# Band attention: one 32-bit product of exponentials and values in place of three 16-bit ones

### Which function is being tuned?

```python
...
        scores = jnp.einsum('bhnqd,bhnkd->bhnqk', qb, k_ctx) * scale
...
        scores = jnp.where(mask[None, None], scores, jnp.finfo(scores.dtype).min)
        probs = jax.nn.softmax(scores, axis=-1)
        out = jnp.einsum('bhnqk,bhnkd->bhnqd', probs, v_ctx)
...
    x = x + _L0_attn_a_ref(_layernorm(x, axis=-1), ...)
    x = x + _L0_ffn_ref(_layernorm(x, axis=-1), ...)
    x = x + _L0_attn_b_ref(_layernorm(x, axis=-1), ...)
    x = x + _L0_ffn_ref(_layernorm(x, axis=-1), ...)
```

### Which lines change?

The transposed exponentials are copied once, in 32 bit: ScalarE copies the first half of a window and VectorE the second. The values are kept as 32-bit numbers, so that a pair of heads takes one 32-bit matmul where it took three 16-bit ones. In the projection the split of v (a copy by ScalarE, a subtraction by GpSimd) goes, and VectorE's addition of the bias writes `V` itself.

```diff
@@ band_project, gpsimd
-                    pool.wait_ge(v_hi, c + 1)
-                    nc.gpsimd.tensor_tensor(
-                        V[:, ds(c * 8, 8), 1, :, 0:DA], v32[:].rearrange("p w (h d) -> p w h d", d=DA),
-                        V[:, ds(c * 8, 8), 0, :, 0:DA], ALU.subtract).then_inc(v_lo, 1)
@@ band_project, scalar
-                    act.wait_ge(v_biased, 1 + c + 1)
-                    nc.scalar.activation(V[:, ds(c * 8, 8), 0, :, 0:DA], v32[:].rearrange("p w (h d) -> p w h d", d=DA),
-                                         ACT.Copy).then_inc(v_hi, 1)
@@ band_project, vector
-                    dve.wait_ge(v_lo, 1 + c)
-                    nc.vector.tensor_tensor(v32[:], psV[:], bvb[:, None, :].broadcast_to([P, 8, D]),
+                    nc.vector.tensor_tensor(V[:, ds(c * 8, 8), :, 0:DA], psV[:].rearrange("p w (h d) -> p w h d", d=DA),
+                                            bvb[:].rearrange("p (h d) -> p h d", d=DA)[:, None].broadcast_to([P, 8, HA, DA]),
                                             ALU.add).then_inc(v_biased, 1)
@@ band_attend
-        Th, Tl = sb("Th", [P, 2, NP_, P], F16), sb("Tl", [P, 2, NP_, P], F16)
-        Vn = sb("Vn", [P, 2, 2, HA * VW], F16)
+        T_ = sb("T", [P, 2, NP_, P])
+        Vn = sb("Vn", [P, 2, HA * VW])
@@ scalar
-                def T_high(n, j, a):
-                    act.wait_ge(exp_transposed, 2 * n + a + 1)
-                    nc.scalar.activation(Th[:, j, 4 * a:4 * a + 4, :], psT[a][:], ACT.Copy).then_inc(T_hi, 1)
+                def copy_first(n, j):
+                    act.wait_ge(exp_transposed, 2 * n + 1)
+                    nc.scalar.activation(T_[:, j, 0:4, :], psT[0][:], ACT.Copy).then_inc(T_first, 1)
@@ vector
-                def T_low(n, j, a):
-                    dve.wait_ge(T_hi, 2 * n + a + 1)
-                    nc.vector.tensor_tensor(Tl[:, j, 4 * a:4 * a + 4, :], psT[a][:], Th[:, j, 4 * a:4 * a + 4, :],
-                                            ALU.subtract).then_inc(T_lo, 1)
+                def copy_second(n, j):
+                    dve.wait_ge(exp_transposed, 2 * n + 2)
+                    nc.vector.tensor_copy(T_[:, j, 4:8, :], psT[1][:]).then_inc(T_second, 1)
@@ tensor, values(n, j)
-                            o = pv[:, p, :, :]
-                            vh, vl = (Vn[:, j, part, 2 * p * VW:(2 * p + 2) * VW] for part in range(2))
-                            nc.tensor.matmul(o, Th[:, j, p, :], vh, start=True, stop=False)
-                            nc.tensor.matmul(o, Th[:, j, p, :], vl, start=False, stop=False)
-                            ins = nc.tensor.matmul(o, Tl[:, j, p, :], vh, start=False, stop=True)
+                            ins = nc.tensor.matmul(pv[:, p, :, :], T_[:, j, p, :], Vn[:, j, 2 * p * VW:(2 * p + 2) * VW],
+                                                   start=True, stop=True)
```

More of the change, by code:

```diff
@@ L177, in band_project @@
         t1, t2, rot = sb("t1", [P, CH]), sb("t2", [P, CH]), sb("rot", [P, 2, CH])
-        v32 = sb("v32", [P, 8, D])
         psX = ps("psX", [P, CH])
@@ L190, in band_project @@
         cos_part, rope_parts, rotated = sem("cos_part"), sem("rope_parts"), sem("rotated")
-        v_biased, v_hi, v_lo = sem("v_biased"), sem("v_hi"), sem("v_lo")
+        v_biased = sem("v_biased")
         xt = io["x"].rearrange("b (t p) d -> p (b t) d", p=P)
@@ L207, in _ @@
             def _(pool):
-                pool.sem_inc(v_lo, 1)
                 pool.sem_inc(qk_lo, 1)
@@ L228, in lows @@
                                                 qk[name, "h"][:, ds(c * CH, CH)], ALU.subtract).then_inc(qk_lo, 1)
-                    pool.wait_ge(v_hi, c + 1)
-                    nc.gpsimd.tensor_tensor(
-                        V[:, ds(c * 8, 8), 1, :, 0:DA], v32[:].rearrange("p w (h d) -> p w h d", d=DA),
-                        V[:, ds(c * 8, 8), 0, :, 0:DA], ALU.subtract).then_inc(v_lo, 1)
                 rstd_of(0, 0)
                 rstd_of(1, 1)
-                nc.gpsimd.memset(V[:, :, 0, :, DA], 1.0).then_inc(zeroed, 1)
-                nc.gpsimd.memset(V[:, :, 1, :, DA], 0.0).then_inc(zeroed, 1)
+                nc.gpsimd.memset(V[:, :, :, DA], 1.0).then_inc(zeroed, 1)
                 nc.gpsimd.memset(K4[:, :, 0:WIN], 0.0).then_inc(zeroed, 1)
@@ L423, in band_attend @@
         max_done, exps_done = sem("max_done"), sem("exps_done")
-        exp_transposed, T_hi, T_lo = sem("exp_transposed"), sem("T_hi"), sem("T_lo")
+        exp_transposed, T_first, T_second = sem("exp_transposed"), sem("T_first"), sem("T_second")
         v_copied, values_done = sem("v_copied"), sem("values_done")
@@ L461, in copy_v @@
                         pool.wait_ge(values_done, n - 1)
-                    nc.gpsimd.tensor_copy(Vn[:, j, None], V[:, ds(n, 1)].rearrange("p n c h w -> p n c (h w)")).then_inc(v_copied, 1)
+                    nc.gpsimd.tensor_copy(Vn[:, j, None], V[:, ds(n, 1)].rearrange("p n h w -> p n (h w)")).then_inc(v_copied, 1)
                 def tile(t, first=False):
@@ L501, in tile @@
                             act.wait_ge(values_done, n - 1)
[L502 to L507, removed]
+                        copy_first(n, j)
+                        if j == 0 and not (first or second):
+                            o_high(t - 2)
+                        if not (last and j == 1):
+                            exps(n + 1, 1 - j, 0)
+                            exps(n + 1, 1 - j, 1)
                 for a in range(2):
@@ L579, in tile @@
                             add(t - 2)
-                        T_low(n, j, 0)
                         if j == 0 and not (first or second):
                             split_o(t - 2)
-                        T_low(n, j, 1)
+                        copy_second(n, j)
                 shift_and_norm(0, 0, first=True, normalise=False)
@@ L618, in transposes @@
                         if not first:
-                            pe.wait_ge(T_lo, 2 * n - 1 + a)
+                            pe.wait_ge((T_first, T_second)[a], n)
                         for p in range(4):
@@ L628, in values @@
                     for a in range(2):
-                        pe.wait_ge(T_lo, 2 * n + a + 1)
+                        pe.wait_ge((T_first, T_second)[a], n + 1)
                         for p in range(4 * a, 4 * a + 4):
-                            o = pv[:, p, :, :]
-                            vh, vl = (Vn[:, j, part, 2 * p * VW:(2 * p + 2) * VW] for part in range(2))
-                            nc.tensor.matmul(o, Th[:, j, p, :], vh, start=True, stop=False)
-                            nc.tensor.matmul(o, Th[:, j, p, :], vl, start=False, stop=False)
-                            ins = nc.tensor.matmul(o, Tl[:, j, p, :], vh, start=False, stop=True)
+                            ins = nc.tensor.matmul(pv[:, p, :, :], T_[:, j, p, :], Vn[:, j, 2 * p * VW:(2 * p + 2) * VW],
+                                                   start=True, stop=True)
                     ins.then_inc(values_done, 1)
@@ L2102, in transformer_layer @@
             K4 = st.sb("K4", [P, 4, WIN + T], F16)
-            V = st.sb("V", [P, NB, 2, HA, VW], F16)
+            V = st.sb("V", [P, NB, HA, VW])
             qk = {(n, part): st.sb(f"{n}{part}", [P, T], F16) for n in "qk" for part in "hl"}
```

### Where does the old version spend its time?

One profiled execution on the slowest core, in us unless ns is written; L12 is line 12 of the kernel. 1 busy time (PEld: TensorE's weight loads), 2 busy tenths in 40 slices (PEclk: granted clock), 3 DMA queues, 4 the chain that ended last, 5 costly groups with the idle time before them and its releaser, 6 DMA issues. The chain is left out here.

```text
span 2010.5 us, 38916 instructions
## 1 busy us (share of the span) xinstructions
PE 1468.2 (73%) x12094; PEld 807.3 (40%) x12094; DVE 1391.9 (69%) x2676; ACT 981.0 (49%) x1957; POOL 1216.7 (61%) x865
## 2 busy tenths in 40 slices
PE   4578885527777239999999999999999752387861
PEld 2266664426666212222222222222222242376751
DVE  6979996735555477777777777777777759246561
ACT  1389995515565113555555555555555303255640
POOL 5577773576406643777777777777777356754183
PEclk9899998559899658999999999999999885699995
DMA  4233001167667110000000000000000000576752
GB/s 138 71 85 138 0 0 29 60 198 235 194 192 231 41 43 1 1 0 0 0 0 0 0 0 0 0 0 0 0 0 0 1 4 1 171 224 202 219 163 71
DMA packets 92564, 136.38 MB, mean 68 GB/s; under 512 B 23352, under 2 KB 68920, under 8 KB 91960
## 3 DMA queue, kind: packets, MB, share of 16 engines
q1 hardware_dynamic: 83416, 115.86, 19.2%
q0 software_dynamic: 8192, 16.79, 2.7%
q10 hardware_dynamic: 864, 2.56, 0.4%
HBM read 90.05 MB, written 35.55 MB: 62 GB/s over the span
## 5 line engine op out<-in xcount | busy, mean ns | idle before, releaser
L1602 POOL TENSOR_TENSOR bh_Es<-bh_Es,bh_E 128x1024 f32<-128x1024 f32 x186 | 437.3, 2351 | 20.6 <-POOL full_OTl L1951 6.6
L1787 ACT ACTIVATE bh_E<-bh_psS 128x1024 f32<-128x1024 f32 x256 | 262.0, 1023 | 278.9 <-PE bh_psS L1670 278.9
L1681 PE MATMUL bh_psO<-bh_E,bh_V 128*64 128x512 f32 x1024 | 276.2, 618 | 0.1
L1872 DVE TENSOR_REDUCE bh_Mx<-bh_psA 128x1 f32<-128x512 f32 x320 | 207.3, 680 | 21.6 <-PE bh_psA L1648 21.6
L1669 PE MATMUL bh_psS<-bh_QH,bh_KH 128*128 128x512 f16 x512 | 196.3, 383 | 0.4 <-ACT bh_QL L1779 0.4
L1670 PE MATMUL bh_psS<-bh_QL,bh_K 128*128 128x512 f16 x512 | 195.3, 381 | 0.0
L1599 POOL TENSOR_TENSOR bh_Es<-bh_E 128x1024 f32<-128x1024 f32 x31 | 72.9, 2351 | 191.0 <-ACT bh_E L1787 165.1
L1234 POOL DMA_INDIRECT scratch_xs<-f_XS,f_slot x128 | 133.4, 1042 | 38.8 <-issue 38.8
L450 POOL TENSOR_TENSOR a_Qx<-band_Q,band_headm 128x1024 f16<-128x1024 f16 x64 | 121.1, 1892 | 59.0 <-PE a_psS L611 59.0
L485 ACT ACTIVATE a_E<-a_psS,a_nb 128x128 f32<-128x128 f32 x512 | 148.5, 400 | 8.2 <-DVE a_nb L524 8.2
L1300 DVE CAST f1m_Hh<-f1m_R 128x512 f16<-128x512 f32 x106 | 55.4, 523 | 121.8 <-ACT f1m_R L1268 121.7
(11 more groups left out here) (396 smaller groups left out, 4435.4 us busy)
## 6 DMA issues: line engine op xcount, KB each, us to landing
f1m_wbuf<-scratch_wblk SPq DMA_DIRECT2D x53, 514.0 KB
f2m_wbuf<-scratch_wblk SPq DMA_DIRECT2D x53, 514.0 KB
f1m_xs<-scratch_xs SPq DMA_DIRECT2D x53, 128.0 KB, 3.8
scratch_y<-f1m_ysb SPq DMA_DIRECT2D x53, 128.0 KB, 2.3
f2m_xs<-scratch_xs SPq DMA_DIRECT2D x53, 128.0 KB
scratch_y<-f2m_ysb SPq DMA_DIRECT2D x53, 128.0 KB, 2.7
scratch_xs<-a_zeros SPq DMA_DIRECT2D x2, 1920.0 KB
scratch_xs<-a_zeros SPq DMA_DIRECT2D x1, 2944.0 KB
```

What stands on the lines that cost most here:

```text
L1602: engine.tensor_tensor(Es[:], Es[:], E[:, t, :], ALU.add).then_inc(summed, 1)
L1681: ins = nc.tensor.matmul(psO[s][DB * a:DB * (a + 1), :], V[:, s, t, :], E[:, t, a * HALF:(a + 1) * HALF], start=(t == 0), stop=(t == KT - 1))
L1787: nc.scalar.activation(E[:, t, :], psS[t % 2][:].rearrange("p a q -> p (a q)"), ACT.Exp, scale=SCALE_B).then_inc(exp_done, 1)
L1872: nc.vector.tensor_reduce(Mx[:, i // 2, i % 2:i % 2 + 1], row_bank(s, i), AX_X, ALU.max).then_inc(max_done, 1)
```

### How fast was the old version?

| | us |
|---|---|
| median of 3 runs | 2010.11 (2009.34 to 2011.76) |
| the profiled execution's own time | 2012.3 |
| its span | 2010.5 |
| TensorE matmul, weight load: busy over the span | 1468.2, 807.3 |
| VectorE, ScalarE, GpSimd: busy over the span | 1391.9, 981.0, 1216.7 |
| band attention from its first masking of q to its last fold | 102.2 to 337.6 |
| busy from 140 to 300 us: TensorE, VectorE, ScalarE, GpSimd | 132.32, 147.23, 145.81, 113.43 |

### What was predicted before the run?

The prediction took a loop through TensorE, waiting for VectorE's normalising before the values, to bound band attention. Its terms summed as 2010 + 70 (32-bit values) + 2 (lower clock) - 4 (projection) = 2078 us, range 2045 to 2096.

### Did it help?

Change in run time: +4.1%.

| | before | changed |
|---|---|---|
| median, us | 2010.93 (2009.34 to 2013.79, 4 runs) | 2094.32 (2091.94 to 2097.19, 4 runs) |
| span of the profiled execution, us | 2010.5 | 2089.1 |
| first load of a score weight, us | 104.3 | 93.1 |
| last fold of a tile, us | 337.6 | 422.3 |
| band attention between the two, us | 233.3 | 329.2 |

The changed kernel is slower: ratio 1.0414, 95% interval 1.0395 to 1.0432, 83 us. The profile places it: attention starts 11.2 us earlier and then takes 95.9 us longer (5.14 us a window instead of 3.65), so that it ends 84.7 us later. What follows attention is the same code and took 1667 to 1681 us in the six profiles of this study, in no order that goes with the edits; a difference of whole times can be off from that of the stage by as much.

The account below looks back on a forecast made before the run.

Parts of the forecast that it names:

- The turn is set by a loop through TensorE: Band attention: TensorE waits only before the values, for VectorE's normalising; removed passes of 0.69 and 0.61 us a window count nothing.
- a bound by those engines: Band attention: VectorE's and ScalarE's 90% are the true bound; about 0.6 us less a window, 38 us, 1970 us; faster 0.07.
- 32-bit loads set the distance of the products: Values in band attention: eight 32-bit matmuls take 1.7 us in place of 0.6, 1.1 us a window, 70 us over 64.
- 1 to 2 us more for windows at a lower clock: Values in band attention: windows at a lower clock add 1 to 2 us more; the sum takes 2.
- 4 us given back in the projection: Projection: last chunk no longer ends with the split of v, VectorE shares less with GpSimd; 4 us less together, an estimate.

### Why the time came out as it did

The change made the kernel 83 us slower, 2094.32 against 2010.93 us, and the main cause is the weight load of the 32-bit products. For each pair of heads a 128 x 128 block of exponentials is loaded to multiply only 18 columns. In 16 bit the products follow each other every 25 ns; in 32 bit each matmul is two records with a load each, 113 ns apart (1.81 us for 16). A window's values take 1.81 us instead of 0.62, inside the loop that sets the pace. With the exponentials copied once in both kernels and the clock at its full 2.4 GHz in both, exchanging three 16-bit products for one 32-bit product (plus two idle matmuls, whose result is not used, placed in a wait of TensorE, where they cost no time) takes band attention from 224.8 to 300.9 us. The second cause is TensorE's clock, which, unless that wait is filled, falls to 1.2 GHz in nearly every one of the 32 tiles of two windows: 28.3 us more. With only the type of the two tiles, exponentials and values, set to 16 bit the changed kernel takes 1975.77 us.

The stage's 95.9 us add up from the experiments, by the length of attention in each profile:

| step | attention, us | difference |
|---|---|---|
| kernel before | 233.3 | |
| single copies, three 16-bit products | 224.8 | -8.5 |
| 32-bit products, wait filled with idle matmuls, clock 1.00 | 300.9 | +76.1 |
| nothing filled: the changed kernel, clock 0.83 to 0.88 | 329.2 | +28.3 |

The start of attention, 11.2 us earlier, makes it +84.7.

The forecast was 2078 us, slower, in a range of 2045 to 2096; the measured time lies in it, 2 us from its end, and that is partly luck: two gains were forecast too small, by 8.5 and 7.2 us, and made up for more than half of a cost that was forecast 26.3 us too small. Step by step:

- *The turn is set by a loop through TensorE (scores, VectorE's maximum and normalising, values), not by the two engines over 90% busy, and the loop holds neither of the removed passes.* Right in the main. With one pass less on each engine and the three 16-bit products kept, VectorE's busy share fell from 92 to 76% and the stage by 8.5 us, where a bound by those engines would have given 38. But the term was taken as 0 and measured -8.5 us: once in each tile the pass on VectorE held up a maximum of the loop by 0.10 us, and a steady tile became 0.17 us shorter, 5.4 us in 32 tiles.
- *32-bit loads set the distance of the products, 107 ns at full clock, 1.7 us a window instead of 0.6, 70 us.* Right, and slightly short: 113 ns, 1.81 us, 76 us. It was read from 64 records with one moving column at 1.2 GHz, 215 ns apart; with 18 columns at 2.4 GHz the distance is half of that, so the loads set it and not the columns. The Trainium skill, page "TensorE: Matmul & The Clock Gate", section "LDWEIGHTS (loading the stationary operand)", has a rule for this: a load takes the number of its columns over 1.2 in ns, for 128 columns an estimate of 107 ns. The trace agrees at 2.4 GHz, with 113 ns; at 1.2 GHz it is 215 ns, twice the rule, and the measurement decides. The section "Weight-path perf modes — Fast Weight Load (FWL) and DoubleRow" of the same page excludes 32-bit weights from the fast weight load. The trace agrees, with 113 ns against 25 in 16 bit.
- *1 to 2 us more for windows at a lower clock.* This step failed. The forecast priced only the windows that run at the lower clock anyway and left the steady stretch at 1.00, without a reason given. The clock fell to 1.2 GHz in nearly every tile, and two idle matmuls in the wait ahead of the values, which kept it at 1.00, brought the stage down by 28.3 us and the whole by 23. The changed kernel's own trace gives the same size: a tile with a fall takes 10.27 us in most cases, a tile without one 9.28 us, as every tile with the wait filled does, and 27 falls of 0.99 us are 27 us.
- *4 us given back in the projection, where the split of v goes and VectorE shares less with GpSimd.* The mechanism was right, the term mis-sized: 11.2 us in the profile, 11.8 us by the run with that part alone (1997.2 against 2008.98 us). The forecast gave 4 us to the end of the last chunk and the engines' meeting together, without a working; yet in five of the eight chunks of the kernel before GpSimd's 2.19 us subtraction lay on VectorE's four normalisations, 2.83 us together there and 1.08 us (chunk at 66 us) without it.

The misses, -8.5 for the passes, +6.1 for the loads, +26.3 for the clock and -7.2 for the projection, are the 16.7 us between the forecast sum of 68 and the profile's 84.7. Without the two that were in the kernel's favour the time would have been some 16 us longer and outside the range.

### What carries over to other kernels?

One 32-bit matmul is not cheaper than three 16-bit ones when the stationary block is large and the moving one small: count the weight loads, two of some 110 ns for 128 columns, against 25 ns each. An engine over 90% busy need not set the time; look for the wait that ends in the same place each turn, and for what lies in the loop around it. When a stage gets more thin products, price the clock as well: compare the time of an unchanged neighbouring instruction (here four transposes, 0.61 or 1.06 us), and see whether idle matmuls in an existing wait keep it.

### What did the hardware show that was not expected?

TensorE's granted clock fell from 2.4 to 1.2 GHz 27 times between 116 and 403 us, although TensorE was 92 to 95% busy by the profile in the stretches from 150 to 400 us. Ahead of the falls in the timelines it had waited 0.64 us and then run 1.8 us of 32-bit products that stream 18 columns each. Neither was enough alone: with 16-bit products the wait of 0.64 us stayed and the clock was 1.00, and with two idle matmuls of 512 columns put into the wait the same 1.8 us of products ran at 1.00 as well. Nor do the two together always bring a fall: at 227 us the changed kernel waited 0.64 us, ran its 1.8 us of products, and the clock stayed up. Whether the shorter wait or the added columns held the clock was not separated. So the busy share of TensorE did not tell the clock that it was granted. A kernel that does extra, useless matmuls was 23 us faster for it.
